# Attention with a routed feed-forward: plain score products three slots later, the router's products two slots later

**Trace summary.** One profiled execution on the slowest core, in us unless ns is written; L12 is line 12 of the kernel. 1 busy time (PEld: TensorE's weight loads), 2 busy tenths in 40 slices (PEclk: granted clock), 3 DMA queues, 4 the chain that ended last, 5 costly groups with the idle time before them and its releaser, 6 DMA issues.

```text
span 578.8 us, 9511 instructions
## 1 busy us (share of the span) xinstructions
PE 497.1 (86%) x3039; PEld 176.0 (30%) x3039; DVE 417.7 (72%) x767; ACT 346.6 (60%) x676; POOL 311.3 (54%) x677
## 2 busy tenths in 40 slices
PE   4489999999999999999999999999999440999920
PEld 2022222223323222332233233222322210577720
DVE  3899888878987997899789879978961420344454
ACT  2037787787787778777876877787688120322200
POOL 5955433664188538646862885386173255155540
PEclk9999999999999999999999999999999875899975
DMA  6346544374427534432552244144210001244258
GB/s 197 57 91 147 95 109 102 84 150 100 96 52 159 120 83 66 84 72 20 100 79 56 56 59 75 36 71 81 38 22 4 0 4 39 56 127 144 81 182 290
DMA packets 127913, 50.38 MB, mean 87 GB/s; under 512 B 105961, under 2 KB 120001, under 8 KB 127864
## 3 DMA queue, kind: packets, MB, share of 16 engines
q1 hardware_dynamic: 123064, 44.82, 37.1%
q0 software_dynamic: 3072, 2.52, 1.5%
q10 hardware_dynamic: 1728, 2.43, 1.1%
HBM read 13.64 MB, written 14.78 MB: 49 GB/s over the span
## 4 chain that ended last, share of the span: by engine, by line
PE 69%; POOL 6%; DVE 6%; DMA 6%; issue 4%; ACT 4%; SPq 2%; POOLq 0%; ACTq 0%; DVEq 0%
PE ps L428 18%; PE ps L404 15%; PE ps L416 10%; PE ps L529 5%; PE ps L543 5%; PE ps L472 4%; PE ps L434 4%; ACT probs L595 3%; DVE neg_max L854 3%; PE ps L462 3%; DMA qm<-qa 2%; PE ps L467 2%; POOL dispatched_rows L1126 1%; PE ps L481 1%; PE ps L476 1%
## 5 line engine op out<-in xcount | busy, mean ns | idle before, releaser
L854 DVE TENSOR_REDUCE neg_max<-ps 128x2 f32<-128x1024 f32 x256 | 308.7, 1219 | 37.3 <-PE ps L416 35.6
L595 ACT ACTIVATE probs<-ps 128x512 f32<-128x512 f32 x512 | 272.7, 605 | 78.9 <-PE ps L404 78.7
L404 PE MATMUL ps<-qm,ks 64*128 64x512 bf16 x512 | 136.0, 386 | 7.7 <-ACT probs L595 5.5
L416 PE MATMUL ps<-ks,qs 64*128 64x512 bf16 x512 | 134.9, 390 | 6.1 <-DVE neg_max L854 5.6
L428 PE MATMUL ps<-probs,va 128*9 128x512 f32 x1024 | 133.9, 595 | 0.1
L404 PEld LDWEIGHTS ps<-qm,ks 64*128 64x128 bf16 x512 | 35.5, 93 | 150.8 <-ACT probs L595 114.8
L1126 POOL DMA_INDIRECT dispatched_rows<-rec,slot x64 | 64.2, 1003 | 25.0 <-issue 16.3
L1062 POOL TENSOR_SCALAR qa<-neg_max 128x16 bf16<-128x16 f32 x32 | 8.4, 262 | 100.2 <-DVE neg_max L854 100.1
L1169 POOL DMA_INDIRECT expert_rows<-y,meta x32 | 31.2, 976 | 40.4 <-DVE y L925 34.6
L416 PEld LDWEIGHTS ps<-ks,qs 64*128 64x128 bf16 x512 | 34.4, 96 | 33.1 <-DVE neg_max L854 18.1
L472 PE MATMUL ps<-yT,rw_s 128*128 128x512 f32 x64 | 37.0, 670 | 0.8 <-ACT yT L626 0.8
(11 more groups left out here) (140 smaller groups left out, 540.0 us busy)
## 6 DMA issues: line engine op xcount, KB each, us to landing
expert_rows<-blank SPq DMA_DIRECT2D x16, 256.0 KB, 2.9
w<-in_L_ffn_ew_dram SPq DMA_DIRECT2D x16, 256.0 KB, 3.1
probs<-expert_rows SPq DMA_DIRECT2D x16, 256.0 KB, 5.7
dispatched_rows<-blank SPq DMA_DIRECT2D x4, 520.0 KB, 3.1
rec_l<-dispatched_rows SPq DMA_DIRECT2D x8, 260.0 KB, 3.9
x_all<-in_L_attn_x_dram SPq DMA_DIRECT2D x8, 256.0 KB, 5.1
out_dram<-probs ACTq DMA_DIRECT2D x8, 256.0 KB, 4.9
dispatched_rows<-rec,slot POOLq DMA_INDIRECT x64, 2.3
```

Of the source, the lines that this page charges most:

```text
L404: pe.matmul(act_bank("exp", G, 2 * j + i), ks[G % 4][head, pair, st * P:(st + 1) * P], qm[G % 2][head, pair, :], start=True, stop=True).th ...
L416: mm = pe.matmul(dve_banks("plain", X, u)[:, i, :], qs[X % 2][head, pair, tt * P:(tt + 1) * P], ks[X % 4][head, pair, :], start=True, stop ...
L595: act.activation(probs[:, st, 2 * pair + i, :], act_bank("exp", G, 2 * j + i), ACT.Exp, scale=SCALE).then_inc(act_read, 1)
L854: v.tensor_reduce(neg_max[X % 2][:, pair, tt, :, 0], dve_banks("plain", X, u), AXIS.X, ALU.max, negate=True).then_inc(dve_read, 1)
```

**Starting point.**

| | before |
|---|---|
| median of 3 runs | 581.66 us (580.41 to 583.36) |
| profiled execution, its own time | 580.55 us |
| its span | 578.8 us |
| PE (TensorE) busy | 497.1 us, 86% of the span |
| DVE (VectorE) busy | 417.7 us, 72% |
| ACT (ScalarE) busy | 346.6 us, 60% |
| POOL (GpSimd) busy | 311.3 us, 54% |

**Task.**

```python
x_h = x.reshape(b, t, h, d).transpose(0, 2, 1, 3)
xw = jnp.einsum('bhtd,hde->bhte', x_h, w_att_val)
att = jnp.einsum('bhte,bhse->bhts', xw, x_h) / jnp.sqrt(jnp.asarray(d, x.dtype))
att = jax.nn.softmax(att, axis=-1)
...
o = jnp.einsum('bhts,bhsd->bhtd', att, vx)
...
logits = jax.nn.relu(x @ rw1 + rb1) @ rw2 + rb2
vals, ids = jax.lax.top_k(logits, K)
...
h = jax.nn.relu(jnp.einsum('enc,ech->enh', disp, ew1) + eb1[:, None, :])
eo = jnp.einsum('enh,ehc->enc', h, ew2) + eb2[:, None, :]
```

**Change tried.**

`plain_of` puts the 8 plain units of group X into slots 5 to 7 of group X-2 and slots 0 to 4 of group X-1, where they stood in slots 2 to 7 of X-2 and 0 and 1 of X-1. In `SMALL`, `yT`, the four `hid` and `logT` move two slots later; `logit` and the first `qv` move one slot later. `zT` stays, and now shares slot 4 of the fourth group with `logT`.

```diff
@@ -44,6 +44,7 @@
 UNITS = HG * TT
+NEAR = 5
 PAIRS = HG * TT // 2
@@ -53,10 +54,10 @@
     (0, 0, "qv", "act", 1, 1), (0, 3, "avT", "dve", 0, 0), (0, 6, "oT", "act", -1, 0),
     (0, 7, "rank", "dve", -2, 0),
     (1, 0, "out", "dve", -1, 0), (1, 3, "avT", "dve", 0, 0),
-    (2, 0, "yT", "act", -1, 0), (2, 2, "hid", "act", -1, 0), (2, 3, "avT", "dve", 0, 0),
-    (2, 4, "hid", "act", -1, 1), (2, 6, "hid", "act", -1, 2),
-    (3, 0, "hid", "act", -1, 3), (3, 2, "logT", "act", -1, 0), (3, 3, "avT", "dve", 0, 0),
-    (3, 4, "zT", "act", 2, 0), (3, 5, "logit", "dve", -1, 0), (3, 6, "qv", "act", 2, 0),
+    (2, 2, "yT", "act", -1, 0), (2, 3, "avT", "dve", 0, 0), (2, 4, "hid", "act", -1, 0),
+    (2, 6, "hid", "act", -1, 1),
+    (3, 0, "hid", "act", -1, 2), (3, 2, "hid", "act", -1, 3), (3, 3, "avT", "dve", 0, 0), (3, 4, "logT", "act", -1, 0),
+    (3, 4, "zT", "act", 2, 0), (3, 6, "logit", "dve", -1, 0), (3, 7, "qv", "act", 2, 0),
 ]
@@ -85,7 +86,7 @@
 def plain_of(G, j):
 
-    return (G + 1, j + PAIRS - 2) if j < 2 else (G + 2, j - 2)
+    return (G + 1, j + PAIRS - NEAR) if j < NEAR else (G + 2, j - NEAR)
```

**Estimate beforehand.** The prediction took TensorE to set the pace in the middle of the kernel. It summed 581.7 + 12.5 + 1.3, less some 2.5 for slack, to 593 us, 8 in 10 between 584 and 601.

**After the run.** Change in run time: +3.0%.

| | before | after |
|---|---|---|
| median of 4 runs | 581.48 us (580.41 to 583.36) | 599.13 us (598.04 to 600.12) |
| profiled execution, its own time | 580.55 us | 600.12 us |
| its span | 578.8 us | 598.4 us |

The change made the kernel 17.65 us slower: ratio 1.030, 95% interval 1.0271 to 1.0329. The profiled execution is the slowest of its four, so spans differ by 19.6 us where the medians differ by 17.65.

The account below looks back on a forecast made before the run.

Parts of the forecast that it names:

- The prediction's term: TensorE stalls between groups because qm lands late: 1.4 us for each of seven batches, about 2.7 for the first, 12.5 us.
- moves that might take waits away: Router's later slots take waits away, one part of the strongest way to no loss or a gain, about 579 us.
- 1.4 us come back at most at the start: At the start, scores wait from qm landing near 37.0 to 38.47; at best 1.4 us of this come back.
- the charge: Three plain pairs, at most 0.61 us each, leave the start's idle stretch for the busy one: about 1.3 us more.
- The 2.5 us taken off for slack: Some 2.5 us subtracted from the sum for slack that the prediction could not place anywhere in the kernel.

**Why the prediction was right about the sum, and what it missed.**

The prediction was 593 us with a range of 584 to 601, slower; measured were 599.13 us. The kernel got 17.65 us slower, from two causes.

**Main cause: the late hand-over into qm, about 11 us.** The prediction said that the last reduction of plain scores would come so late that GpSimd's split of the maxima and the 3.1 us of the transposing DMA no longer fit before the next group, and that TensorE would stand still for 0.9 us after the second group of a batch. In the trace after, it waits 0.82 us in the batch that the prediction had read, after 1.09 us from reduction to DMA and 3.10 us from the DMA to the product. Its waits for qm rose from 1.3 to 14.0 us; 1.95 us of these stand before the very first group and 12.1 us before later ones. With the plain products alone three slots later the kernel took 592.52 us against 581.47; two slots later it took 581.46. With GpSimd released after the fourth reduction instead of the eighth, the maxima of two of a group's four heads left out and the DMA into qm ahead of the one into qs, all waits but one of 1.2 us before the very first group were gone and the changed kernel took 586.68 us; the same edit in the kernel before saved 1.55 us, which leaves 599.13 - 586.68 - 1.55 = 10.9 us.

The prediction's term was 12.5 us, and the waits before later groups add up to 12.1, but the parts differ. It put 0.9 us after the second group and 0.3 after the third; the waits were 0.64 and 0.63 us on average over the seven later batches. It put 0.2 us after the first, where TensorE waited in one batch only, none after the fourth, where it waited once, 0.93 us, and 2.7 us into the first batch, where 1.6 us stood. The wait after the third group was mostly reached another way: GpSimd, which works in program order, came 5 us later to the maxima of the group before, so that in the batch looked at its next split of queries and the DMAs behind it were 0.7 us late. The Trainium skill, page DMA: Bandwidth & Descriptors, section Rules for kernel authors, says to issue a DMA early, do compute, and wait on its semaphore late; the run with the earlier release is that rule's case here.

**Missed: the router's later slots, about 7 us.** The prediction counted them only on the other side, as moves that might take waits away. With the router's products alone late the kernel took 591.65 us, 10.2 more, and with the hand-over made early in both kernels the moves cost 586.68 - 579.48 = 7.2 us. Two things did it. First, the fourth group of a batch, already the longest at 14.27 us, got another `hid` product of 1.06 us; with `logit` and `qv` in their old slots it took 15.03 us. What the other groups gave away came back only in part: even with the hand-over early, the second group, which lost 0.78 us of `yT`, was 0.31 us shorter, and the third, with 1.06 us of `hid` out and `yT` in, 0.03 us; with the hand-over as it is the third ended when qm landed, and that hung on GpSimd's queue. Second, `logit` in slot 6 made the next plain product wait for one of VectorE's two pairs of banks, which cost some 0.4 us as most of the reduction of 1.23 us was covered by other products, and `qv` in slot 7 made the next `qv` wait 0.27 us for ScalarE; with both in place the fourth group took 15.77 us. Putting these two back took the kernel from 591.65 to 585.65 us. The Trainium skill, page Perfetto Trace Analysis, section Optimization Strategy, says that the same gap repeated on the engine that should be saturated can mean too little SBUF or PSUM for the next tile; the wait behind `logit` is of that kind, with two pairs of banks, and here another order of the products removed it with the same two pairs.

**The causes overlap.** Alone they cost 11.05 and 10.2 us, 21.2 together, and in one kernel 17.65. The lengthenings of the second and third group don't add up: the second took 0.65 us more with the plain products late, 0.18 less with the router late, and 0.18 more with both, where 0.47 would be the sum; the third 0.67, 0.26 and 0.62. With the plain products late both mostly end in a wait for qm, and what TensorE is spared or given ahead of that wait changes its length and not when it ends.

**The start and the moved products.** The prediction let 1.4 us come back at most at the start and charged 1.3 us for three pairs of plain products that join the busy stretch. Scores did start 1.07 us earlier (37.40 instead of 38.47 us), but by slot 1 of the second group the profiled execution was 1.0 us behind (52.90 against 51.90). Over all the kernels profiled this point lay between 51.05 and 53.74 us, and it differed by 2.0 us between two whose plain products stood in their old slots, so what the start gave back is not shown. Nor is the charge: with the plain products two slots later, so two pairs moved, the time was that of before within about 1.3 us either way, and two thirds of the charge are 0.9 us.

**The 2.5 us taken off for slack** had no row behind them, and no slack showed up. They offset a hand-over term that was 1.6 us too large and the charge that no run shows, so that the sum without the router came so near was in part luck. The step that failed is the one that gave the router's moves no price. The forecast was 599.13 - 593 = 6.1 us short, less than the router's 7.2 us, and the range was wide enough to hold the time without that term.

**What to carry to other kernels.**

Slack of a hand-over between engines is spent whole before anything shows: work it out as the time from the last producer's end through every hop (here 1.23 + 1.09 + 3.1 us) against the slots left, and look for the first slot at which it turns negative. Then ask what else stands behind the late step on the same engine: an engine that works in program order passes the delay on. A small product moved by one slot is not free either: ask whether its group is the longest, whether the group that gives it away can really end sooner, and what now stands between two uses of the same rotating banks.

**What the runs showed of the hardware that was not expected.**

TensorE's granted clock near the start differs between profiled executions. Windows of the kernel after (us, busy of PE, PEld, DVE, ACT and POOL, then the granted clock, DMA share and GB/s):

```profile
15.00:22.00 7.00, 2.28 (x4) 0.64 (x6) 4.67 (x43) 0.00 (x0) 6.07 (x17) 0.65 0.46 80
22.00:36.00 14.00, 9.22 (x30) 2.82 (x26) 12.63 (x11) 1.11 (x3) 12.96 (x26) 0.50 0.36 67
36.00:42.00 6.00, 4.60 (x16) 1.66 (x16) 1.89 (x2) 2.75 (x8) 1.55 (x4) 0.58 0.33 62
```

In the profiled execution of before it was 1.00 in all three. A clock of 0.50 is the lower of the two levels, 1.2 GHz, and it fell here before the first product of TensorE that the change moves (29.86 us). Up to 36 us the readings differ but the durations don't: a pair of plain products took 0.61 us and the first `qv` 2.07 us in both executions, and VectorE's reductions set the pace in most of that stretch. Behind it, the second `qv` took 2.07 us in the kernel after and 1.13 us before, about the 1.0 us by which the second group was late. That is at most some 1 us of the 17.65, and the clock doesn't sort the times: executions of the changed kernel with mean clocks of 0.931, 0.934, 0.934 and 0.952 took 600.12, 598.49, 598.04 and 599.78 us. Why the clock differs stays open.

The issue of a transposing DMA holds its queue for 1.23 us as a rule, but single ones took longer, also on the path to qm. In the run with the plain products alone late (chain of waits):

```profile
174.91 2.14 SPq L317
...
177.14 3.69 DMA qm<-qa
...
180.87 0.39 PE ps L405 x2
```

That third group took 15.08 us. The next batch's took 14.95 us, with an issue of 2.34 us in the same place; the two after it took 13.77 and 13.39. In the changed kernel the longest third group, 15.04 us, had an issue of 1.96 us there. What held these issues up was not tried.
